# GNN kernel on one core: the exponentials move next to the messages, and the destination terms move over the gather ring

## The chip, the core and the metric

The kernel runs on one NeuronCore of a Trainium2 chip. The core has five engines that run side by side and wait for each other through semaphores: TensorE (PE in the profile, with its weight loads as PEld), VectorE (DVE), ScalarE (ACT), GpSimd (POOL) and SyncE (SP). The metric is the device time of one execution in microseconds, as the median of several executions.

## What is computed

Two graph layers over 6250 nodes and 100000 edges, sorted by destination. The change touches only the first, an attention layer with 8 heads of 64 columns:

```python
h = jax.nn.leaky_relu(feat @ W.T + b, negative_slope=NEG_SLOPE)   # feat: relu(layernorm(x))
e_src = jnp.sum(h * w_att_src, axis=-1)
e_dst = jnp.sum(h * w_att_dst, axis=-1)
e = jax.nn.leaky_relu(e_src[src] + e_dst[dst], negative_slope=NEG_SLOPE)
m = jax.ops.segment_max(e, dst, num_segments=N)
ex = jnp.exp(e - m[dst])
s = jax.ops.segment_sum(ex, dst, num_segments=N)
a = ex / s[dst] * dist
msg = h[src] * a[:, :, None]
out = jax.ops.segment_sum(msg, dst, num_segments=N)
```

The layer's output is added to x. The second layer (a mean over neighbours, two 512x512 products, a norm) reads the result. Destinations are drawn as 6250 times a uniform number squared, so the first nodes have many edges and the last few.

## The kernel before

The program has these stages, in order of time:

1. **Node stage** (to about 400 us): norm, product with W, head sums, for 49 tiles of 128 nodes. The table `h_tab` goes to HBM.
2. **Edge terms** (to 671 us): `ed_e` receives the destination term and `es_all` the source term of each edge and head, 6272 columns each. Both lie in the buffer `edf`.
3. **Maximum by destination** (671 to 755 us): VectorE adds `ed_e` to `es_all` in 13 groups (L1547, counted by semaphore `t_sum`), and then runs long scans over `fwd`, which is the same memory as `es_all` (L1562, L1565; `t_v` reaches 22 at the last one).
4. **Exponentials** (755 to 771 us): PE transposes back, DVE subtracts (L1617), ACT takes the exponential (L760), DVE multiplies into `coef` (L1612).
5. **Walk 0** (777 to 1862 us): the sum of messages, below.
6. **Walk 1** (1872 us to the end): the second layer, in the same manner, with its own operations.

Edges are handled in 784 tiles of 128 edges, or 392 pairs. In walk 0 each pair u goes through these steps:

- **Gather**: ScalarE copies two columns of indices into `idx_ring` (L750). GpSimd issues two indirect DMAs (L666), each of which brings 128 rows of 512 numbers of `h_tab` into slot u mod 8 of `g_ring`. A slot is free when VectorE and ScalarE have read it (semaphores `msg0`, `msg_act0`). SyncE passes on the landings as `in0` (L576).
- **Weigh**: each row times its eight coefficients goes to `msg`, slot u mod 5. VectorE takes 12 of the pair's 16 heads in one operation (L1631), ScalarE the other four in four (L773).
- **One-hots**: VectorE writes two 128x128 matrices (L1467), `oh_rest[0]` and `oh_rest[1]` (or `oh_first` for a node tile's first pair). Each may be overwritten only when its last product is done.
- **Products**: `add0` on PE multiplies each one-hot by the 512 message columns (L1090) and by the 9 columns of exponentials and a one (L1092), in plain fp32. The trace shows each product as two matmul instructions, each with a weight load.

The outer loop goes over 49 node tiles. A pair that straddles two node tiles is multiplied twice, so PE runs 439 pair steps for 392 pairs. When a node tile is done, VectorE makes the divisors (L1652, L1655), ScalarE divides (L785), VectorE adds x and takes moments (L1660, L1235), ScalarE takes the root and, a tile later, the normed rows (L790, L797). On ScalarE this stands ahead of the next pairs' L750 and L773, in program order.

In memory, `edf` (12544 columns) was freed and other buffers lie over it: `msg` from its start, and the first 4352 columns of `g_ring` over its end.

Of the kernel before, what the change touches and what calls it, by code (L numbers as in the profile page):

```python
# [13 lines left out]
F32 = mybir.dt.float32  # L14
# [4 lines left out]
ALU = mybir.AluOpType  # L19
# [31 lines left out]
EW = HEADS + 1  # L51
COUNT_STEPS, PLACE_STEPS = 8, 17
# [20 lines left out]
def gnn_kernel(nc, x, src, dst, dist, w0t, b0, att_src, att_dst, wst, wnt, bias, gamma, beta, out):  # L73
# [17 lines left out]
    with ctx:  # L91
# [25 lines left out]
        ex_buf = sb("ex_buf", [P, TILES * EW])  # L117
# [51 lines left out]
        with nc.sbuf_tensor("msg", [P, WEIGHED * GW], F32) as msg:  # L169
            pass  # L170
# [40 lines left out]
        ed_e = edf[:, 0:CHUNK]  # L211
        es_all = edf[:, CHUNK:2 * CHUNK]
        fwd = edf[:, CHUNK:2 * CHUNK]
# [12 lines left out]
        ex3 = ex_buf[:, :].rearrange("p (t h) -> p t h", h=EW)  # L226
# [459 lines left out]
        def _(act):  # L686
# [65 lines left out]
            act.wait_ge(t_v, 22)  # L752
# [13 lines left out]
            def weigh_act(u):  # L766

                act.wait_ge(in0, u + 1)
                if not isinstance(u, int) or u > AHEAD:
                    act.wait_ge(done_b0, u - WEIGHED + 1 + WORK)  # L770
                for h in range(HEADS - ACT_HEADS, HEADS):
                    col = DIM + h * HEAD_DIM
                    last = act.activation(msg[:, bass.ds((u % WEIGHED) * GW + col, HEAD_DIM)],  # L773
                                          g_ring[:, bass.ds((u % RING) * GW + col, HEAD_DIM)], ACT.Copy,
                                          scale=coef[:, bass.ds((2 * u + 1) * HEADS + h, 1)])
                last.then_inc(msg_act0, 1)

            def normalise0(d, k):

                act.wait_ge(f_rr, d + 1)  # L780
                wait(act, x1_out[k], 8 * (d - k))
                act.copy(rdeg[:, bass.ds(d, 1)], rr[k][:, HEADS:EW])
                for h in range(HEADS):
                    cols = slice(h * HEAD_DIM, (h + 1) * HEAD_DIM)
                    last = act.activation(hn[k][:, cols], ps[k][:, cols], ACT.Copy, scale=rr[k][:, h:h + 1])  # L785
                last.then_inc(f_w, 1)
# [143 lines left out]
        def _(pe):  # L930
# [158 lines left out]
            def add0(k, one_hot, u, t, start):  # L1089
                mm(ps[k][:, :], one_hot[:, :], msg[:, bass.ds((u % WEIGHED) * GW + t * DIM, DIM)],  # L1090
                   start=start, stop=True, skip_group_check=True)
                return mm(ps[2 + k][:, 0:EW], one_hot[:, :], ex_buf[:, bass.ds((2 * u + t) * EW, EW)],  # L1092
                          start=start, stop=True, skip_group_check=True)
# [120 lines left out]
        def _(dve):  # L1214
# [309 lines left out]
            dve.memset(coef[:, TILES * HEADS:], 0.0)  # L1524

# [100 lines left out]
            def weigh(u):  # L1626


                dve.wait_ge(in0, u + 1)
                heads = 2 * HEADS - ACT_HEADS  # L1630
                tt(msg[:, bass.ds((u % WEIGHED) * GW, heads * HEAD_DIM)].rearrange("p (a e) -> p a e", e=HEAD_DIM),  # L1631
                   g_ring[:, bass.ds((u % RING) * GW, heads * HEAD_DIM)].rearrange("p (a e) -> p a e", e=HEAD_DIM),
                   coef[:, bass.ds(2 * u * HEADS, heads)].unsqueeze(2).to_broadcast([P, heads, HEAD_DIM]),
                   ALU.mult).then_inc(msg0, 1)
# [13 lines left out]
            def divisors0(d, k, lo):  # L1648


                tile_done(dve, d + 1, lo, done_f0, done_b0)
                ts(r9[k][:, :], ps[2 + k][:, 0:EW], 0.5, None, ALU.max).then_inc(f_r9, 1)  # L1652
                dve.wait_ge(f_r9, d + 1)
                wait(dve, f_w, d - 1)
                dve.reciprocal(rr[k][:, :], r9[k][:, :]).then_inc(f_rr, 1)  # L1655
# [138 lines left out]
```

## Time and profile before

| | |
|---|---|
| median of 3 runs | 3071.42 us (3067.85 to 3073.43) |
| the profiled execution's own time | 3073.95 us |
| its span in the trace | 3072.1 us |
| walk 0, as a share of the span | 1085 us of 3072 |
| PE / DVE / ACT / POOL busy over the whole span | 2562.9 / 2221.4 / 1541.6 / 2041.6 us |

"Busy" counts the time in which an engine has an instruction running. Matmul ends are modelled, so what PE really takes is better read from the distance between two starts. An idle time is put down to what ended it; "issue" means that nothing the profile shows was waited for.

### The profile page before, as it was taken

Reading aid. Unit: us, or ns where it says so; the run is one execution under the profiler, and the core shown is the slowest. Engines: PE = TensorE matmul, PEld = TensorE weight load, DVE = VectorE, ACT = ScalarE, POOL = GpSimd, SP = SyncE. Lnnn points to the kernel's source line nnn. Section 1 sums busy time; section 2 is a strip of 40 time slices with the busy share of each in tenths; the row PEclk is TensorE's granted clock in tenths of the full one; section 3 lists DMA queues with packets and bytes.
Section 4 is the critical chain, followed back from the end, with each engine's and each line's share of the span. In section 5 each row is a group of like instructions: output and inputs, shape, how many; then the busy total and the mean of one; then the engine's idle time right before and its main releaser. Section 6 shows DMA issues by size and latency. Waiting matters only on the chain.

```text
span 3072.1 us, 73991 instructions
## 1 busy us (share of the span) xinstructions
PE 2562.9 (83%) x12252; PEld 1560.2 (51%) x12253; DVE 2221.4 (72%) x4830; ACT 1541.6 (50%) x4149; POOL 2041.6 (66%) x1976
## 2 busy tenths in 40 slices
PE   6887999982899999999999895767778888888887
PEld 3334889971455555555555453444444444445544
DVE  7785877889656666666666776666778777777775
ACT  2332000012555555555666665666677676666664
POOL 3455777761777777777777764777777766665551
PEclk9997999985999999999999997567899999999999
DMA  4554555531777777777787775777777776666663
GB/s 115 135 146 117 161 162 158 160 83 35 220 207 206 222 214 223 224 229 233 237 240 232 229 230 166 202 200 214 215 225 233 226 223 206 198 214 196 201 198 99
DMA packets 239590, 586.18 MB, mean 191 GB/s; under 512 B 66566, under 2 KB 66567, under 8 KB 239420
## 3 DMA queue, kind: packets, MB, share of 16 engines
q0 software_dynamic: 134848, 412.37, 47.1%
q10 hardware_dynamic: 71124, 148.93, 14.6%
q1 hardware_dynamic: 33576, 24.43, 2.9%
q8 instruction: 14, 0.23, 0.0%
q14 instruction: 28, 0.23, 0.0%
HBM read 532.07 MB, written 52.54 MB: 190 GB/s over the span
## 4 chain that ended last, share of the span: by engine, by line
PE 44%; issue 16%; DVE 14%; DMA 11%; DVEq 5%; POOL 4%; ACT 3%; ACTq 2%; POOLq 0%; SPq 0%
PE banks L1090 10%; PE banks L1126 9%; DMA g_ring<-h_tab,idx_ring 9%; PE banks L1033 6%; PE banks L1161 6%; PE banks L1170 5%; POOL g_ring L666 4%; PE banks L984 2%; DMA xt<-x 2%; DVE st L1235 1%; PE banks L1019 1%; PE banks L1092 1%; DVE edf L1506 1%; PE banks L1030 1%; DVE ohr_rest L1467 1%
## 5 line engine op out<-in xcount | busy, mean ns | idle before, releaser
L666 POOL DMA_INDIRECT g_ring<-h_tab,idx_ring x1568 | 1614.1, 1029 | 724.2 <-issue 417.3
L1090 PE MATMUL banks<-msg,oh_rest 128*128 x1560 | 855.8, 638 | 71.9 <-DVE oh_rest L1467 49.1
L773 ACT ACTIVATE msg<-g_ring,coef (+1 forms) x1572 | 418.3, 336 | 279.2 <-SPq L576 165.7
L1126 PE MATMUL banks<-ex_buf,ohr_rest 128*128 x780 | 412.4, 529 | 162.9 <-DVE ohr_rest L1467 162.0
L850 ACT ACTIVATE ex_buf<-g_ring (+1 forms) x393 | 415.3, 1057 | 167.2 <-SPq L582 126.1
L1092 PEld LDWEIGHTS banks<-ex_buf,oh_rest 128*128 128x128 f32 x1560 | 296.6, 190 | 373.5 <-issue 373.5
L1631 DVE TENSOR_TENSOR msg<-g_ring,coef (+1 forms) x393 | 377.5, 961 | 135.9 <-SPq L576 85.3
L1467 DVE TENSOR_SCALAR oh_rest<-iod,dst_e 128x128 f32<-128x128 f32 x780 | 236.2, 312 | 217.5 <-PE banks L1092 184.8
L647 POOL DMA_INDIRECT es_r<-es_tab,st_i x294 | 295.9, 1006 | 107.6 <-issue 87.4
L1709 DVE TENSOR_TENSOR coef<-g_ring,ex_buf (+1 forms) x393 | 272.0, 692 | 120.4 <-ACT banks L853 90.0
L1126 PE MATMUL banks<-coef,ohr_rest 128*128 x780 | 338.3, 434 | 0.0
L1126 PEld LDWEIGHTS banks<-ex_buf,ohr_rest 128*128 128x128 f32 x780 | 164.0, 210 | 329.3 <-issue 308.8
L1467 DVE TENSOR_SCALAR ohr_rest<-iod,dst_e 128x128 fp32r<-128x128 f32 x780 | 218.6, 312 | 150.6 <-PE banks L1126 111.6
L1033 PE MATMUL banks<-es,g_ring 128*128 128x200 bf16 x2940 | 300.3, 250 | 0.0
L1090 PEld LDWEIGHTS banks<-msg,oh_rest 128*128 128x128 f32 x1560 | 235.2, 190 | 88.2 <-issue 86.7
L1711 DVE TENSOR_TENSOR coef<-g_ring,banks (+1 forms) x393 | 267.0, 679 | 0.0
L1033 PEld LDWEIGHTS banks<-es,g_ring 128*128 128x128 bf16 x2940 | 259.8, 98 | 0.4
L853 ACT ACTIVATE banks<-g_ring (+1 forms) x393 | 230.7, 587 | 46.5 <-DVE coef L1711 46.0
L750 ACT COPY idx_ring<-src_e (+1 forms) x801 | 146.0, 184 | 157.9 <-issue 73.1
L1092 PE MATMUL banks<-ex_buf,oh_rest 128*128 x1560 | 222.7, 215 | 0.0
L745 ACT COPY ex_buf<-edf 128x512 f32<-128x512 f32 (+1 forms) x13 | 8.2, 632 | 400.7 <-DVE edf L1550 400.6
L1126 PEld LDWEIGHTS banks<-coef,ohr_rest 128*128 128x128 f32 x780 | 168.2, 216 | 43.3 <-issue 22.5
(199 smaller groups left out, 3196.4 us busy)
## 6 DMA issues: line engine op xcount, KB each, us to landing
ex_buf<-node_tab ACTq DMA_DIRECT2D x49, 512.0 KB
g_ring<-h_tab,idx_ring POOLq DMA_INDIRECT x1568, 3.8
xt<-x ACTq DMA_DIRECT2D x94, 256.0 KB, 3.4
ex_buf<-low_rows ACTq DMA_DIRECT2D x49, 320.0 KB
scan<-block_rows ACTq DMA_DIRECT2D x49, 320.0 KB
h_tab<-ho SPq DMA_DIRECT2D x49, 256.0 KB, 3.0
x_tab<-hn ACTq DMA_DIRECT2D x49, 256.0 KB, 4.6
h_tab<-ho ACTq DMA_DIRECT2D x49, 256.0 KB, 3.6
```

The lines of the kernel that those rows point to most:

```text
L647: pool.indirect_dma_start(es_r[k][:, c * HEADS:(c + 1) * HEADS], None, es_tab, bass.IndirectOffsetOnAxis(ap=st_i[k][:, c:c + 1], axis=0)). ...
L666: pool.indirect_dma_start(g_ring[:, k * GW + t * DIM:k * GW + (t + 1) * DIM], None, table, bass.IndirectOffsetOnAxis(ap=idx_ring[:, 2 * m ...
L773: last = act.activation(msg[:, bass.ds((u % WEIGHED) * GW + col, HEAD_DIM)], g_ring[:, bass.ds((u % RING) * GW + col, HEAD_DIM)], ACT.Copy ...
L850: act.activation(ring(hi_r, u, SPLIT, GW), ring(g_ring, u, RING, GW), ACT.Copy)
L1033: last = mm(o, ohv[k][q][:, edges], es3[:, (3 * q + m) * SPREAD:(3 * q + m + 1) * SPREAD], start=False, stop=(q == 1 and m == 2), skip_gro ...
L1090: mm(ps[k][:, :], one_hot[:, :], msg[:, bass.ds((u % WEIGHED) * GW + t * DIM, DIM)], start=start, stop=True, skip_group_check=True)
L1092: return mm(ps[2 + k][:, 0:EW], one_hot[:, :], ex_buf[:, bass.ds((2 * u + t) * EW, EW)], start=start, stop=True, skip_group_check=True)
L1126: last = mm(ps[k][:, :], one_hot[:, :], part[:, bass.ds((u % SPLIT) * GW + t * DIM, DIM)], start=start and part is hi_r, stop=True, skip_g ...
L1467: return ts(o, iod[k][:, :], dst_e[:, bass.ds(2 * u + t, 1)], None, ALU.is_equal)
L1631: tt(msg[:, bass.ds((u % WEIGHED) * GW, heads * HEAD_DIM)].rearrange("p (a e) -> p a e", e=HEAD_DIM), g_ring[:, bass.ds((u % RING) * GW, h ...
L1709: tt(lo_r[:, bass.ds(slot, DIM)], g_ring[:, bass.ds(raw, DIM)], hi_r[:, bass.ds(slot, DIM)].bitcast(F32), ALU.subtract)
L1711: tt(lo_r[:, bass.ds(slot + DIM, DIM)], g_ring[:, bass.ds(raw + DIM, DIM)], hi_p[:, bass.ds((u % 2) * DIM, DIM)], ALU.subtract).then_inc(l ...
```

## The change

Two things are changed.

- **Products of 256 and 265 columns.** A row of `msg` grows from 512 to 521 columns (`MT`): 512 message columns and then the 9 columns of exponentials and the one. ScalarE copies these from `ex_buf` for both tiles of a pair, one operation more per pair. `add0` multiplies the first 256 columns and then the other 265, instead of 512 and 9. Readers of the sums take heads 4 to 7 and the divisors from the second bank. VectorE now weighs heads 0 to 5 of each tile, and ScalarE heads 6 and 7 of each tile, instead of 12 heads in a row and the last four.
- **The halves of `edf` are swapped.** `es_all` and `fwd` lie first, `ed_e` lies at the end, over the gather ring. ScalarE stages the first eight pairs of indices when the last `ed_e` has been added (`t_sum` 13) and no longer after the last scan (`t_v` 22), and GpSimd's first 16 gathers follow them.

```diff
-        ex_buf = sb("ex_buf", [P, TILES * EW])
+        ex_buf = sb("ex_buf", [P, (TILES + 2) * EW])
...
-        with nc.sbuf_tensor("msg", [P, WEIGHED * GW], F32) as msg:
+        with nc.sbuf_tensor("msg", [P, WEIGHED * 2 * MT], F32) as msg:
...
-        ed_e = edf[:, 0:CHUNK]
-        es_all = edf[:, CHUNK:2 * CHUNK]
-        fwd = edf[:, CHUNK:2 * CHUNK]
+        es_all = edf[:, 0:CHUNK]
+        fwd = edf[:, 0:CHUNK]
+        ed_e = edf[:, CHUNK:2 * CHUNK]
...
-            act.wait_ge(t_v, 22)
+            act.wait_ge(t_sum, -(-TPC // 4))
             for u in range(RING):
                 stage(u, idx0)
...
-                for h in range(HEADS - ACT_HEADS, HEADS):
-                    col = DIM + h * HEAD_DIM
-                    last = act.activation(msg[:, bass.ds((u % WEIGHED) * GW + col, HEAD_DIM)],
-                                          g_ring[:, bass.ds((u % RING) * GW + col, HEAD_DIM)], ACT.Copy,
-                                          scale=coef[:, bass.ds((2 * u + 1) * HEADS + h, 1)])
+                act.copy(msg[:, bass.ds((u % WEIGHED) * 2 * MT, 2 * MT)].rearrange("p (t c) -> p t c", t=2)[:, :, DIM:MT],
+                         ex_buf[:, bass.ds(2 * u * EW, 2 * EW)].rearrange("p (t c) -> p t c", t=2))
+                for t in range(2):
+                    for h in range(HEADS - ACT_HEADS // 2, HEADS):
+                        last = act.activation(msg[:, bass.ds((u % WEIGHED) * 2 * MT + t * MT + h * HEAD_DIM, HEAD_DIM)],
+                                              g_ring[:, bass.ds((u % RING) * GW + t * DIM + h * HEAD_DIM, HEAD_DIM)],
+                                              ACT.Copy, scale=coef[:, bass.ds((2 * u + t) * HEADS + h, 1)])
...
             def add0(k, one_hot, u, t, start):
-                mm(ps[k][:, :], one_hot[:, :], msg[:, bass.ds((u % WEIGHED) * GW + t * DIM, DIM)],
+                at = (u % WEIGHED) * 2 * MT + t * MT
+                mm(ps[k][:, 0:HALF], one_hot[:, :], msg[:, bass.ds(at, HALF)],
                    start=start, stop=True, skip_group_check=True)
-                return mm(ps[2 + k][:, 0:EW], one_hot[:, :], ex_buf[:, bass.ds((2 * u + t) * EW, EW)],
+                return mm(ps[2 + k][:, 0:HALF + EW], one_hot[:, :], msg[:, bass.ds(at + HALF, HALF + EW)],
                           start=start, stop=True, skip_group_check=True)
```

On TensorE, in the loop of walk 0 over a node tile's pairs, one pair step stands like this before (ISA rows compute addresses; line numbers are those of each kernel):

```order
398 L1090 ISA [waits hot_a0,msg_act0,msg0]
399 L1090 MATMUL banks<-msg,oh_rest 128x512
400 L1092 ISA
401 L1092 MATMUL banks<-ex_buf,oh_rest 128x9
402 L1090 ISA [waits hot_b0]
403 L1090 MATMUL banks<-msg,oh_rest 128x512
404 L1092 ISA
405 L1092 MATMUL banks<-ex_buf,oh_rest 128x9
```

And like this in the changed kernel:

```order
398 L1097 ISA [waits hot_a0,msg_act0,msg0]
399 L1097 MATMUL banks<-msg,oh_rest 128x256
400 L1099 ISA
401 L1099 MATMUL banks<-msg,oh_rest 128x265
402 L1097 ISA [waits hot_b0]
403 L1097 MATMUL banks<-msg,oh_rest 128x256
404 L1099 ISA
405 L1099 MATMUL banks<-msg,oh_rest 128x265
```

The waits and the number of products are the same; the columns are divided otherwise, and nothing reads `ex_buf` any more.

On ScalarE, in the same loop, one pair stands like this before:

```order
118 L750 COPY idx_ring<-src_e 128x2
119 L768 REGISTER_ALU
120 L770 REGISTER_ALU [waits in0]
121 L773 ISA [waits done_b0]
122 L773 ISA x2
123 L773 ACTIVATE msg<-g_ring,coef 128x64
124 L773 ISA x2
125 L773 ACTIVATE msg<-g_ring,coef 128x64
```

And like this in the changed kernel, where the copy of 2x9 columns stands ahead of the four activations, behind the same waits:

```order
118 L752 COPY idx_ring<-src_e 128x2
119 L770 REGISTER_ALU
120 L772 REGISTER_ALU [waits in0]
121 L773 ISA [waits done_b0]
122 L773 ISA
123 L773 COPY msg<-ex_buf 128x2x9
124 L777 ISA x2
125 L777 ACTIVATE msg<-g_ring,coef 128x64
```

On ScalarE, ahead of walk 0, the staging of the first eight pairs stands in the same place as before, with another wait. Before:

```order
95 L747 COPY scan<-banks 128x128 [waits t_tr]
96 L750 COPY idx_ring<-src_e 128x2 [waits t_v]
97 L750 COPY idx_ring<-src_e 128x2 x7
98 L756 DMA xt<-x 128x512 x2
99 L760 ACT_TABLE_LOAD
```

In the changed kernel:

```order
95 L749 COPY scan<-banks 128x128 [waits t_tr]
96 L752 COPY idx_ring<-src_e 128x2 [waits t_sum]
97 L752 COPY idx_ring<-src_e 128x2 x7
98 L758 DMA xt<-x 128x512 x2
99 L762 ACT_TABLE_LOAD
```

## Rows read from the trace of the kernel before

**Rows 1.** Busy (x instructions) of PE, PEld, DVE, ACT, POOL in three stretches; granted clock, DMA share, GB/s.

```profile
777.00:1862.00 1085.00, 995.78 (x3512) 553.63 (x3511) 719.51 (x1646) 623.59 (x2471) 808.60 (x768) 1.00 0.75 222
1880.00:2100.00 220.00, 158.85 (x360) 92.12 (x361) 149.32 (x344) 142.96 (x259) 168.50 (x170) 0.64 0.71 203
2340.00:2480.00 140.00, 113.09 (x372) 63.89 (x371) 110.00 (x257) 98.47 (x178) 104.47 (x105) 0.96 0.76 228
```

**Rows 2.** Gathers alone (L666) in three stretches of walk 0: POOL busy, clock, DMA.

```profile
855.00:955.00 100.00, 76.23 (x79) 1.00 0.71 204
...
1355.00:1455.00 100.00, 78.05 (x73) 1.00 0.78 236
...
1755.00:1862.00 107.00, 60.41 (x57) 1.00 0.66 201
```

**Rows 3.** The gathers by their line: ns least/median/most over both walks.

```profile
L666 POOL DMA_INDIRECT g_ring<-h_tab,idx_ring x1568: 940/946/1714, 755.6 to 3013.9; - x196
```

**Rows 4.** Timeline of PE in walk 0: start us, us, operation.

```profile
1499.45 0.59 PE L1090 MATMUL banks<-msg,oh_rest 128*128 x1
1499.88 0.28 PE L1092 MATMUL banks<-ex_buf,oh_rest 128*128 x2
1500.02 1.10 PE L1090 MATMUL banks<-msg,oh_rest 128*128 x2
1500.96 0.28 PE L1092 MATMUL banks<-ex_buf,oh_rest 128*128 x2
```

**Rows 5.** Timeline, POOL and DVE, at two places of walk 0.

```profile
881.49 0.94 POOL L666 DMA_INDIRECT g_ring<-h_tab,idx_ring  x1 [0.30 <-issue]
881.75 0.96 DVE L1631 TENSOR_TENSOR msg<-g_ring,coef  x1 [0.51 <-SPq L576]
...
1430.74 0.96 DVE L1631 TENSOR_TENSOR msg<-g_ring,coef  x1
1430.94 1.58 POOL L666 DMA_INDIRECT g_ring<-h_tab,idx_ring  x1 [0.31 <-issue]
```

**Rows 6.** Timeline of one late node tile with four pairs: PE, DVE, ACT.

```profile
1838.83 1.12 PE L1090 MATMUL banks<-msg,oh_first 128*128 x2
...
1848.61 0.28 PE L1092 MATMUL banks<-ex_buf,oh_rest 128*128 x2
...
1851.17 1.12 PE L1090 MATMUL banks<-msg,oh_first 128*128 x2
...
1853.73 0.21 DVE L1655 RECIPROCAL rr<-r 128x9 f32<-128x9 f32 x1
...
1854.08 1.74 ACT L785 ACTIVATE hn<-banks,rr 128x64 f32<-128x64 f32 x8
...
1857.74 1.06 ACT L773 ACTIVATE msg<-g_ring,coef  x4 [0.36 <-issue]
...
1859.49 1.06 ACT L773 ACTIVATE msg<-g_ring,coef  x4 [0.35 <-issue]
```

**Rows 7.** A small copy on ScalarE by its line: ns least/median/most.

```profile
L750 ACT COPY idx_ring<-src_e x801: 173/187/240, 754.5 to 3038.4; - x156, 128x2 int32<-128x2 int32 x5
```

**Rows 8.** Timeline of the stretch ahead of walk 0 and of its start.

```profile
706.56 13.22 DVE L1565 TENSOR_TENSOR_SCAN edf<-same,edf 128x6272 f32<-128x6272 bf16 x1
...
755.63 0.94 POOL L666 DMA_INDIRECT g_ring<-h_tab,idx_ring  x1 [79.10 <-ACT idx_ring L750]
...
776.57 2.07 PE L1090 MATMUL banks<-msg,oh_first 128*128 x2 [7.88 <-DVE oh_first L1467]
...
784.82 0.96 DVE L1631 TENSOR_TENSOR msg<-g_ring,coef  x1 [0.22 <-issue]
...
786.61 0.98 POOL L666 DMA_INDIRECT g_ring<-h_tab,idx_ring  x1 [2.89 <-DVE msg L1631]
```

**Rows 9.** Timeline of the end of walk 0: the last gather, and walk 1's first.

```profile
1839.65 1.38 POOL L666 DMA_INDIRECT g_ring<-h_tab,idx_ring  x1 [0.30 <-issue]
...
1872.19 1.01 POOL L666 DMA_INDIRECT g_ring<-h_tab,idx_ring  x1 [31.16 <-DMA h_tab<-ho]
```

More of the change, by code:

```diff
@@ L51 @@
 EW = HEADS + 1
+MT = DIM + EW
+HALF = DIM // 2
 COUNT_STEPS, PLACE_STEPS = 8, 17
@@ L225, in gnn_kernel @@
         ones_b = scan[0:96, spare + DIM // 2:spare + DIM // 2 + P // 2].bitcast(BF16)
-        ex3 = ex_buf[:, :].rearrange("p (t h) -> p t h", h=EW)
+        ex3 = ex_buf[:, 0:TILES * EW].rearrange("p (t h) -> p t h", h=EW)
         s_w = sem("s_w"); s_row = sem("s_row"); s_ec = sem("s_ec"); s_dist = sem("s_dist"); s_ds = sem("s_ds"); s_w1 = sem("s_w1")
@@ L783, in normalise0 @@
                 for h in range(HEADS):
-                    cols = slice(h * HEAD_DIM, (h + 1) * HEAD_DIM)
-                    last = act.activation(hn[k][:, cols], ps[k][:, cols], ACT.Copy, scale=rr[k][:, h:h + 1])
+                    bank = ps[k] if h < HEADS // 2 else ps[2 + k]
+                    col = h % (HEADS // 2) * HEAD_DIM
+                    last = act.activation(hn[k][:, h * HEAD_DIM:(h + 1) * HEAD_DIM], bank[:, col:col + HEAD_DIM], ACT.Copy,
+                                          scale=rr[k][:, h:h + 1])
                 last.then_inc(f_w, 1)
@@ L1524, in _ @@
             dve.memset(coef[:, TILES * HEADS:], 0.0)
+            dve.memset(ex_buf[:, TILES * EW:], 0.0)
             by_group = "p (c j h) -> p j c h"
@@ L1629, in weigh @@
                 dve.wait_ge(in0, u + 1)
[L1630 to L1634, printed above, removed]
+                heads = HEADS - ACT_HEADS // 2
+                width = heads * HEAD_DIM
+                tt(msg[:, bass.ds((u % WEIGHED) * 2 * MT, 2 * MT)].rearrange("p (t c) -> p t c", t=2)[:, :, 0:width]
+                   .rearrange("p t (a e) -> p t a e", e=HEAD_DIM),
+                   g_ring[:, bass.ds((u % RING) * GW, GW)].rearrange("p (t c) -> p t c", t=2)[:, :, 0:width]
+                   .rearrange("p t (a e) -> p t a e", e=HEAD_DIM),
+                   coef[:, bass.ds(2 * u * HEADS, 2 * HEADS)].rearrange("p (t a) -> p t a", t=2)[:, :, 0:heads]
+                   .unsqueeze(3).to_broadcast([P, 2, heads, HEAD_DIM]), ALU.mult).then_inc(msg0, 1)
             def hot_first(walk, d, u, k, bufs, ready, done):
@@ L1651, in divisors0 @@
                 tile_done(dve, d + 1, lo, done_f0, done_b0)
-                ts(r9[k][:, :], ps[2 + k][:, 0:EW], 0.5, None, ALU.max).then_inc(f_r9, 1)
+                ts(r9[k][:, :], ps[2 + k][:, HALF:HALF + EW], 0.5, None, ALU.max).then_inc(f_r9, 1)
                 dve.wait_ge(f_r9, d + 1)
```

## The prediction

> **What bounds the kernel now.** I read the busy table by stage first, then the gathers by stretch, then the timeline of a steady part and of a late node tile.
>
> Walk 0 takes 1085 us, and in it the table shows PE busy for 996, at a granted clock of 1.00 [rows 1]. That looks like a PE-bound stage, but it overstates. A pair step on PE costs twice 1.08 us: from one 9-column product to the next it is 1500.96 - 1499.88 [rows 4]. With 439 steps that is 951 us of 1085. The reader should also see the other row of that table: POOL, 809 us busy with 768 gathers [rows 1]. Each gather is followed by 0.30 us in which nothing is waited for [rows 5], so GpSimd's own sequence is 1.053 + 0.30 = 1.36 us a gather, 2.71 us a pair, and 768 of them are 1040 us. GpSimd is nearer to being the bound than PE for most of the walk.
>
> The gathers by stretch say where this holds [rows 2]. At 855 to 955 us there are 79 gathers in 100 us at 0.965 us each (76.23 / 79), at 1355 to 1455 there are 73 at 1.069. In both, busy time and 0.30 us a gather add up to the whole stretch: GpSimd never pauses. In the last stretch 57 gathers cost only 60.4 + 17 us of the 86 that they span, up to the last one near 1840 [rows 9]: here GpSimd is held back, by slots of the ring that come free late. So the walk has two parts. To about 1455 us GpSimd sets the pace, and after it the chain of PE, VectorE and ScalarE does. By the square law of the destinations, node tile d starts near pair 391 x sqrt(d / 48.8): the first 21 tiles hold 256 pairs, the other 28 hold 136, or 4.86 each. That boundary is where the counts of gathers put 1455 us.
>
> Why is a gather longer than its median of 0.946 us, up to 1.714 [rows 3]? The timeline shows it. A gather issued 0.20 us after the start of VectorE's weighing took 1.58 us; one issued 0.26 us before that start took 0.94 [rows 5]. The first ends 0.82 us after the weighing does, and so do the others that I looked at. GpSimd's work waits for that operation to end when it falls behind its start. The excess over the median is a matter of phase between two engines.
>
> **The change, part by part.**
>
> *The products.* PE loses nothing in columns: 512 + 9 or 256 + 265 are the same 521. What goes is the exposure of the weight loads behind a product of 9 columns. One instruction of 512 columns takes 0.43 us (1499.45 to 1499.88), the four of a tile 1.08 [rows 4]. By columns alone, at 0.84 ns each (0.43 / 512), a tile would be 2 x 521 x 0.84 = 0.875 us. The other bound is the longer reading of the same product, 0.94 us for two instructions (1500.02 to 1500.96) [rows 4], which gives 0.94 x 521 / 512 = 0.96. Weight loads that lie under 0.43 us of columns should lie under half of that too, so I take the value near the lower end, 0.90 a tile, and **1.80 us a pair step in place of 2.16**.
>
> TensorE: Matmul & The Clock Gate (the Trainium skill), section Back-to-back issue gap, gives 518 cycles for 512 columns, 262 for 256 and about 60 for anything to 64. By it a tile before would be 0.96 us and after 0.89, a gain of 0.15 us a step where the rows give 0.36; the measured 1.08 contradicts its value for the narrow product with a weight load of its own.
>
> *ScalarE.* It gets one copy of 18 columns a pair. The nearest row is a copy of 2 columns at 0.187 us [rows 7]. Bounds are 0.10 (the next operation starts before it ends) and 0.30 (with its address computation); I take 0.22. The four activations stay. A pair of ScalarE then costs 1.97 in place of 1.75 (1857.74 to 1859.49, [rows 6]). Under the gathers' pace of 2.6 this is hidden. In late tiles it is not; that is counted below.
>
> *VectorE.* The same 768 elements in one operation, cut as 2 x 384 and not as one run: 0.96 us as before [rows 5]. Zero, and if the cut cost up to 0.1 us the pace of 2.6 a pair would still hide it.
>
> *The early gathers.* They can now go out from about 704 us in place of 755.63 [rows 8]. But the first weighing waits for SyncE's signal after its weight loads, not for a gather, and the 17th gather waits for a slot. Before, GpSimd ran through its 16, got a few further and then stood for 2.89 us with a full ring until 786.61 [rows 8]. A head start in front of a queue that fills anyway is worth nothing: **zero**. If there were no such stop it would be 2 us. On the way the 16 gathers meet three scans of 13.2 us each, of which one starts at 706.56 [rows 8], and some thirty small operations on VectorE that are on the path. If each of the 14 gathers that fall there delayed one of these by 0.1 us, that is 1.4 us lost.
>
> SBUF — State Buffer (the Trainium skill), section SBUF: two separate sides, says that VectorE and GpSimd share a port pair, that an operation with two SBUF inputs takes it for its whole length against GpSimd's reads, and that the other blocks fully. The weighing is such an operation and [rows 5] agree. By it a gather issued during a scan would take up to 13 us, which hurts nobody at that time.
>
> **The sum, on the profiled execution (3073.95 us, of which 3072.1 is the span; it lies 2.5 us over the median).**
>
> 1. Start of the walk. PE runs at half clock there: 2.07 us for the two wide products of the first tile [rows 8], over about three steps. What frees the slot at 786.61 is the fourth weighing, which follows PE. Saved: 3 x 0.4 = 1.2 us.
> 2. 786.6 to 1455 us, 490 gathers, GpSimd's pace. PE's speed does not count here by itself. Its use is that it catches up sooner after each node tile: a boundary costs PE one step more and 1.5 us of waits. It made that up at 2.6 - 2.16 = 0.44 us a pair, so over 8 pairs, and will at 2.6 - 1.8 = 0.8, so over 4. While it lags, weighings drift over the starts of gathers; when it keeps up, they start with the landing, in the good phase of the first pair in [rows 5]. Mean duration over the six stretches is 463.8 us / 453 = 1.024 (first and last in [rows 2]), an excess of 0.078 us over the median. I halve it: 0.039 x 490 = 19 us. Bounds: 0, and all of it, 38 us.
> 3. 1455 to 1861 us, 28 late tiles, 406 us, 14.3 us each. With four pairs a tile takes 12.34 us (1838.83 to 1851.17, [rows 6]); that is five steps of 2.16 and 1.5 of waits. With PE at 1.80 it would be 10.5, but ScalarE takes over. From the end of a tile's last pair but one (1848.61 + 0.28) VectorE serially weighs, makes one-hots and divisors (1853.73), ScalarE divides (1854.08), takes a root, issues two DMAs, and only then weighs the third pair of the new tile, until 1858.80: 9.9 us, and 10.1 with the copy. Each further pair is 1.97, and the last product 1.80. So a tile of four takes 10.1 + 1.8 = 11.9, and one of n takes 11.9 + 1.97 (n - 4). At 4.86 this is 13.6 in place of 14.3, times 28: 19 us; I take 17, since tiles of six and more may be held by gathers at 2.6 a pair. Bounds: 0, and the gathers' own floor, 272 x 1.25 = 340, so 66 us.
> 4. The last step: 0.4 us. Walk 1 starts when the last rows are stored [rows 9] and keeps its length; nothing in it is changed.
>
> Together 1.2 + 19 + 17 + 0.4 = 38 us: 3036 against 3073.95, and **3034 us** against the median.
>
> **The rivals.**
>
> *A. No gain: the phase stays as bad and ScalarE takes all of the rest.* For it: GpSimd never pauses before 1455, and 9.9 us of each late tile are not PE's. Against it: before 955 us, where tiles are long, the gathers are at 0.965 already. Then 1 to 6 us are saved, 3066 to 3071. Chance 0.11. Next to it a small gain of 6 to 16 us, if only one of the two terms comes at a quarter: 0.07.
>
> *B. More: nearly all excess goes and late tiles run at the gathers' pace.* Terms of 35 and 45 us give 3071 - 82 = 2990. For it speaks that VectorE's part of the 9.9 us begins at PE's signals and could shrink too. Against it, that most of it is serial on VectorE and ScalarE. Chance 0.13.
>
> *C. Slower: the new phase is the bad one.* With PE out of the way every weighing starts at a fixed time after a landing, and a landing at a fixed time after a gather's issue. If that time puts the start less than 0.5 us ahead of a gather's issue, one gather of each pair is longer by some 0.5 us: 392 x 0.5 = 196, less the 82 that the excess costs now (0.107 x 768), so 114 us slower, near 3185. It decides when the mean duration goes over 1.053 + 38 / 768 = 1.10. Against it: the good pair of [rows 5] is from a time when VectorE waited for the landing. Chance 0.09.
>
> *D. PE's clock falls.* In walk 1 PE is granted 0.64 where it has long pauses and 0.96 where they are shorter [rows 1]. In the changed walk 0 it streams 1.75 us of each 2.6. At 0.8 a step is 2.25 us, still below 2.6, so the first part would not notice, but each late tile would take 0.45 us more: 13 us of the gain. It is in the range, not a case of its own.
>
> **How the numbers follow.** The forecast (a gain of 16 to 61 us, 3010 to 3055) has 0.60, A 0.11 with the small gain 0.07, B 0.13, C 0.09. A measurement of this kernel tells about 0.2%, 6 us. Faster: 0.60 + 0.07 + 0.13 = 0.80; same 0.11; slower 0.09. The range from 3000 to 3064 holds the forecast, the small gain, two thirds of B and a little of A.
>
> **What the changed profile would show.** Right: products of a tile 0.90 us apart in steady state; gathers at a mean near 1.01 us to 1400 us; VectorE waiting for SyncE's landings more than for PE; late tiles of four pairs near 11.9 us with PE waiting for ScalarE's messages; first gathers at 704 us and again a stop of GpSimd near 785; walk 1 as long as before. Wrong: a mean gather duration at or over 1.05, a clock in walk 0 below 0.9, or products still 1.08 us apart.

## The result, and the profile after

| | kernel before | changed kernel |
|---|---|---|
| median | 3069.12 us (3061.26 to 3073.43, 7 runs) | 3054.25 us (3046.56 to 3066.23, 7 runs) |
| the profiled execution's own time / span | 3073.95 / 3072.1 us | 3063.71 / 3061.9 us |
| walk 1's first gather in the trace | 1872.19 us | 1856.39 us |

The ratio is 0.9954, with a 95% interval from 0.9938 to 0.997: some 14 us faster. The forecast was 38 us, at 3034; the measured time lies in the range given, near its upper end.

The busy table by stage, to be laid beside [rows 1] (busy us and count of PE, PEld, DVE, ACT, POOL; granted clock, DMA share, GB/s):

```profile
777.00:1846.00 1069.00, 882.01 (x3509) 630.30 (x3507) 712.54 (x1645) 703.72 (x2857) 801.13 (x766) 1.00 0.75 223
1880.00:2100.00 220.00, 167.03 (x381) 95.26 (x381) 152.45 (x347) 143.16 (x260) 168.21 (x171) 0.63 0.71 203
2340.00:2480.00 140.00, 113.20 (x366) 63.98 (x364) 107.80 (x250) 96.55 (x175) 98.39 (x99) 0.95 0.73 221
```

PE gave up 114 us of busy time in walk 0, at the same granted clock of 1.00. ScalarE rose by 80, the copies. POOL stands at 801 for 809, and the walk is only some 16 us shorter: PE's 114 us are mostly not on the path.

The step on PE came out as forecast. In the timeline of a steady part, the second products of two tiles:

```profile
1508.34 0.61 PE L1099 MATMUL banks<-msg,oh_rest 128*128 x2
...
1509.22 0.61 PE L1099 MATMUL banks<-msg,oh_rest 128*128 x2
```

0.88 us a tile, 1.76 a pair. The new copy on ScalarE, by its line (ns least/median/most):

```profile
L773 ACT COPY msg<-ex_buf x393: 190/207/264, 771.4 to 1845.2; - x195, 128x18 f32<-128x18 f32 x2
```

The gathers alone in three stretches, to be laid beside [rows 2]:

```profile
855.00:955.00 100.00, 76.19 (x78) 1.00 0.72 205
...
1355.00:1455.00 100.00, 77.74 (x74) 1.00 0.76 232
...
1755.00:1846.00 91.00, 50.40 (x48) 1.00 0.66 200
```

A gather takes 0.977 and 1.051 us in the first two, where it took 0.965 and 1.069. The bad phase is still met. This gather starts 0.20 us behind the start of a weighing:

```profile
1499.77 0.96 DVE L1640 TENSOR_TENSOR msg<-g_ring,coef  x1 [0.46 <-issue]
...
1499.97 1.58 POOL L668 DMA_INDIRECT g_ring<-h_tab,idx_ring  x1 [0.30 <-ACT msg L777]
```

To see where the 16 us came from I took the start of all 784 gathers of walk 0 from both traces. The table gives some of them, and for three parts of the walk the mean duration and GpSimd's stops (idle time beyond the 0.30 us behind each gather):

| gathers | before: mean us, stops us | after: mean us, stops us | the lead of after at the end of the part |
|---|---|---|---|
| 22 to 200 | 1.013, 0 | 0.998, 0 | 6.2 us (4.4 at gather 50) |
| 200 to 480 | 1.059, 0 | 1.048, 0 | 9.1 us |
| 480 to 784 | 1.074, 19.1 | 1.075, 12.6 | 15.0 us |

So of the lead 3.4 us are there at gather 22, 5.7 come from shorter gathers up to gather 480 (near 1394 us), and 5.9 from fewer stops in the late tiles. The run with the new products alone (below) repeats the last two, with 6.4 and 5.5 us.

Where a gather starts says when GpSimd was free, and not yet when the pair was worked on. I therefore also counted the weighings. Pair 240 is weighed 3.3 us after its second gather has ended on GpSimd, in both kernels, and pair 360 only 18 us after: in the late tiles the ring fills up. From the weighing of pair 240 to that of pair 391 it takes 450.9 us before and 443.6 us after, so the late tiles are worth 7.3 us there.

### The profile page after: what moved, and what is told of

It reads as the page before. It is cut to its first block, busy times and chain, and to the rows that moved or that the text cites. A ratio compares the mean times of both kernels' runs of the same rounds, so it can differ in the third digit from the quotient of the medians.

```text
span 3061.9 us, 74775 instructions
## 1 busy us (share of the span) xinstructions
PE 2456.1 (80%) x12252; PEld 1639.7 (54%) x12253; DVE 2216.2 (72%) x4831; ACT 1623.5 (53%) x4542; POOL 2070.7 (68%) x1976
## 4 chain that ended last, share of the span: by engine, by line
PE 35%; issue 18%; DMA 14%; DVE 12%; POOL 11%; DVEq 4%; ACT 3%; ACTq 2%; SPq 0%; POOLq 0%
PE banks L1133 9%; DMA g_ring<-h_tab,idx_ring 8%; POOL es_r L649 6%; PE banks L1168 6%; PE banks L1177 5%; PE banks L1097 5%; POOL g_ring L668 5%; PE banks L1099 4%; PE banks L990 2%; DMA xt<-x 2%; DMA st_i<-src_g 2%; DMA es_r<-es_tab,st_i 2%; DVE st L1242 1%; DVE ohr_rest L1474 1%; DVE coef L1722 1%
## 5 line engine op out<-in xcount | busy, mean ns | idle before, releaser
L668 POOL DMA_INDIRECT g_ring<-h_tab,idx_ring x1568 | 1644.2, 1049 | 683.8 <-issue 428.7
L1097 PE MATMUL banks<-msg,oh_rest 128*128 x1560 | 503.3, 404 | 162.1 <-DVE oh_rest L1474 82.2
L1099 PE MATMUL banks<-msg,oh_rest 128*128 x1560 | 476.0, 386 | 0.0
L1097 PEld LDWEIGHTS banks<-msg,oh_rest 128*128 128x128 f32 x1560 | 264.6, 189 | 342.8 <-issue 316.1
L1474 DVE TENSOR_SCALAR oh_rest<-iod,dst_e 128x128 f32<-128x128 f32 x780 | 228.9, 306 | 156.6 <-PE banks L1099 123.5
L1099 PEld LDWEIGHTS banks<-msg,oh_rest 128*128 128x128 f32 x1560 | 295.8, 190 | 42.1
L752 ACT COPY idx_ring<-src_e (+1 forms) x801 | 146.0, 184 | 103.4 <-issue 87.5
```

Source lines behind the costliest of these rows:

```text
L668: pool.indirect_dma_start(g_ring[:, k * GW + t * DIM:k * GW + (t + 1) * DIM], None, table, bass.IndirectOffsetOnAxis(ap=idx_ring[:, 2 * m ...
L1097: mm(ps[k][:, 0:HALF], one_hot[:, :], msg[:, bass.ds(at, HALF)], start=start, stop=True, skip_group_check=True)
L1099: return mm(ps[2 + k][:, 0:HALF + EW], one_hot[:, :], msg[:, bass.ds(at + HALF, HALF + EW)], start=start, stop=True, skip_group_check=True)
L1474: return ts(o, iod[k][:, :], dst_e[:, bass.ds(2 * u + t, 1)], None, ALU.is_equal)
```

## The experiments

All ratios are to the kernel before, which ran beside each on the same chip. The unknowns were: which of the two edits pays; whether the collision of gather and weighing is what GpSimd loses; what hides PE's gain; what ScalarE's copy costs.

**One edit alone.** The products, with `edf` laid out as before:

```diff
-        es_all = edf[:, 0:CHUNK]
-        fwd = edf[:, 0:CHUNK]
-        ed_e = edf[:, CHUNK:2 * CHUNK]
+        ed_e = edf[:, 0:CHUNK]
+        es_all = edf[:, CHUNK:2 * CHUNK]
+        fwd = edf[:, CHUNK:2 * CHUNK]
...
-            act.wait_ge(t_sum, -(-TPC // 4))
+            act.wait_ge(t_v, 22)
```

> The changed kernel with the halves of edf as before and the first gathers after the last scan (t_v 22): the products alone. Theory 1 (the early gathers are worth nothing, because GpSimd stops with a full ring anyway): within 2 us of the changed kernel, so 13 to 17 us faster than before. Rival (the early start is what was gained, since the gathers set the pace of the walk): 0 to 5 us faster than before only.

And the same edit the other way, put into the kernel before, whose products stay as they are:

> The kernel before with only the halves of edf swapped and the gathers after t_sum 13. Theory 1: 0 to 3 us faster than before (walk 0 begins 1.5 us earlier in the changed trace, because SyncE's signal came 1.4 us earlier). Rival: most of the changed kernel's gain, 10 us or more. In the trace three gathers of about 13 us beside the three scans, and the scans at 13.2 to 13.3 us as before.

Measured: the products alone 3053.59 against 3067.41 us, ratio 0.9952 (0.9935 to 0.9968); the early gathers alone 3068.06, ratio 0.9998 (0.9987 to 1.0008). The products are the whole gain. With the early gathers alone GpSimd's later pace is the one before (1.011, 1.060, 1.074 us a gather in the three parts, 19.1 us of stops), although its trace too reaches gather 22 earlier than the kernel before, by 2.6 us. So the 3.4 us at the start can't be put down to the products.

**No collision.** The weighing reads the coefficients of each pair from PSUM, where VectorE puts them one pair ahead with a small copy. The gathers read SBUF and the table as before. In the changed kernel:

```diff
+        coef_p = banks[2][:, 0:16 * 2 * HEADS]
...
+            def lift(u):
+                copy(coef_p[:, bass.ds((u % 16) * 2 * HEADS, 2 * HEADS)],
+                     coef[:, bass.ds(2 * u * HEADS, 2 * HEADS)]).then_inc(t_v, 1)
...
             def weigh(u):
+                dve.wait_ge(t_v, u + 23)
...
-                   coef[:, bass.ds(2 * u * HEADS, 2 * HEADS)].rearrange("p (t a) -> p t a", t=2)[:, :, 0:heads]
+                   coef_p[:, bass.ds((u % 16) * 2 * HEADS, 2 * HEADS)].rearrange("p (t a) -> p t a", t=2)[:, :, 0:heads]
...
+                lift(u + 1)
```

> The changed kernel, in which VectorE copies a pair's 16 coefficients to PSUM (one small copy a pair more) and weighs from there, so that the weighing has one input in SBUF and one in PSUM. Theory 1 (a gather waits for an operation with two SBUF inputs): gathers of walk 0 at a mean of 0.95 to 0.97 us in place of 1.05, only the few beside the addition of x longer; pace to gather 480 1.25 to 1.27 us; 30 to 45 us faster than the changed kernel, 3010 to 3025. Rival (long gathers come from the load on the DMA queues and meet the weighing by chance): mean stays 1.04 or more, and the extra copy makes it 0 to 15 us slower than the changed kernel.

And the same in the kernel before:

> The same move of the coefficients to PSUM in the kernel before. Theory 1 (GpSimd sets the pace in the first two thirds, PE is close behind): gathers at 0.95 to 0.97 us, but PE with 2.16 us a step and 1.5 us a node tile then holds the later part, so 15 to 30 us faster than before, and the distance to the run with narrower products grows from 15 to 25 us or more. Rival (DMA load): no faster than before.

Measured: in the changed kernel 3057.37 us, ratio 0.996 (0.9946 to 0.9975); in the kernel before 3084.48 against 3067.41, ratio 1.0061 (1.0037 to 1.0085). Both times miss what was expected: the first is no faster than the changed kernel, the second 17 us slower than the kernel before. But the collision is gone in both. In the timeline of the changed kernel with PSUM, a gather that starts 0.34 us into a weighing is no longer held:

```profile
1206.43 0.96 DVE L1646 TENSOR_TENSOR msg<-g_ring,banks  x1 [0.39 <-issue]
...
1206.77 0.95 POOL L669 DMA_INDIRECT g_ring<-h_tab,idx_ring  x1 [0.30 <-issue]
```

The gathers alone from 800 to 1400 and from 1400 to 1800 us, first in the changed kernel, then in the changed kernel with PSUM:

```profile
800.00:1400.00 600.00, 462.50 (x451) 1.00 0.74 218
1400.00:1800.00 400.00, 302.94 (x282) 1.00 0.78 238
```

```profile
800.00:1400.00 600.00, 444.64 (x468) 1.00 0.76 226
1400.00:1800.00 400.00, 250.46 (x264) 1.00 0.75 223
```

Up to 1400 us 468 gathers go out and not 451, at 0.950 us each and not 1.025. After it each is still cheap (0.949), but only 264 go out for 282. What holds them there is named by the group of gathers in walk 0 (count, busy, mean ns, then the idle time before them and what ended it), first of the changed kernel and then of the one with PSUM:

```profile
L668 POOL DMA_INDIRECT g_ring<-h_tab,idx_ring x766 | 801.7, 1047 | 247.8 <-issue 197.2 <-ACT idx_ring L752 24.7 <-DVE msg L1640 22.0
```

```profile
L669 POOL DMA_INDIRECT g_ring<-h_tab,idx_ring x767 | 729.8, 951 | 323.6 <-issue 169.0 <-DVE msg L1646 110.5 <-ACT idx_ring L753 38.0
```

The stops behind VectorE's weighings rise from 22 to 110 us. At gather 480 this kernel leads the changed one by 24.8 us (1369.03 for 1393.87), and at gather 783 it is 3.7 us behind it (1828.36 for 1824.66). Some 11 of the 24.8 us are gathers that had only run ahead into the ring, since the weighing of pair 240 leads by 13.8 us. The price that I see is VectorE's extra copy, 0.17 us a pair in the serial chain of the late tiles, where a tile of four pairs takes 12.6 to 13.3 us in place of 12.0 to 12.7. In the kernel before the same copy makes it 12.9 to 13.5, for 12.2 to 12.9.

The pair of runs tells a second thing. With gathers that nothing lengthens, the products are worth 3084.48 - 3057.37 = 27 us; with gathers that the weighing holds, 14. In the traces the narrower products gain 15.3 us from gather 22 to 480 where gathers are free, and 5.7 where they are held: there GpSimd's lengthened sequence hid the rest of what PE gave. From gather 480 on it is 12.1 for 5.9 us, with the extra copy in both chains; what makes that difference isn't shown.

**ScalarE's share.** Two heads of a pair on ScalarE and 14 on VectorE in place of four and 12, and then six and 10:

```diff
-ACT_HEADS = 4
+ACT_HEADS = 2
```

> The changed kernel with two heads of a pair on ScalarE and 14 on VectorE, in place of 4 and 12. Theory S (late node tiles are paced by ScalarE, whose pair takes 1.9 to 2.05 us): a pair on ScalarE falls by 0.48 us, late tiles of five pairs from 14.5 to 13.3 us, 10 to 25 us faster than the changed kernel. Rival V (VectorE's chain paces them): the weighing grows from 0.96 to about 1.1 us, late tiles grow by 0.1 to 0.2 us a pair, 5 to 25 us slower.

> The changed kernel with six heads on ScalarE and 10 on VectorE. Theory S: ScalarE's pair at 2.4 to 2.5 us, so late tiles of five pairs 17 us and more, 40 to 80 us slower than before. Rival V: the weighing at 0.8 us relieves VectorE and lengthens fewer gathers, the same or faster than the changed kernel.

Measured: with two heads 3054.55 against 3070.53 us, ratio 0.9947 (0.9926 to 0.9967), the same as the changed kernel; with six 3116.18, ratio 1.0147 (1.0123 to 1.017), some 60 us slower than it and 46 slower than the kernel before. So neither expectation for two heads came true, and for six heads the time is that of theory S. With two heads a late tile of four pairs takes 11.5 to 12.3 us and GpSimd's stops there fall from 12.6 to 2.1 us, but the weighing is 1.10 us long and lengthens the gathers to 1.076 and 1.095 us in the second and third part (for 1.048 and 1.075). One gives what the other takes. With six heads GpSimd never stops in the first part; then it does, for 15 us in the second part and 90 in the third, which fits ScalarE's longer pair.

**The copy of the 9 columns left out** but for the first five pairs and the last tiles, so that the sums of exponentials are wrong and only the time counts:

```diff
-                act.copy(msg[:, bass.ds((u % WEIGHED) * 2 * MT, 2 * MT)].rearrange("p (t c) -> p t c", t=2)[:, :, DIM:MT],
-                         ex_buf[:, bass.ds(2 * u * EW, 2 * EW)].rearrange("p (t c) -> p t c", t=2))
+                if isinstance(u, int):
+                    act.copy(msg[:, bass.ds((u % WEIGHED) * 2 * MT, 2 * MT)].rearrange("p (t c) -> p t c", t=2)[:, :, DIM:MT],
+                             ex_buf[:, bass.ds(2 * u * EW, 2 * EW)].rearrange("p (t c) -> p t c", t=2))
```

> The changed kernel, but the exponentials are copied next to the messages for the first five pairs only and old ones are used afterwards, so the sums of exponentials are other numbers; everything else runs as in the changed kernel. It prices the copy on ScalarE. Theory S: 0.22 to 0.25 us a pair less in some 136 late pairs, 10 to 30 us faster than the changed kernel. Rival V: within 4 us of it.

Measured: 3050.09 us, ratio 0.9931 (0.9912 to 0.9951). The copies are 80 us of ScalarE's time and 4 to 7 us of the kernel's; the intervals of the two ratios overlap, so even that is not certain. The gathers stay at 1.050 and 1.075 us.

**Half of PE's work left out**, the first product of each edge tile but a node tile's first, so that heads 0 to 3 are summed over a few edges only:

```diff
-                mm(ps[k][:, 0:HALF], one_hot[:, :], msg[:, bass.ds(at, HALF)],
-                   start=start, stop=True, skip_group_check=True)
+                if start:
+                    mm(ps[k][:, 0:HALF], one_hot[:, :], msg[:, bass.ds(at, HALF)],
+                       start=start, stop=True, skip_group_check=True)
```

> The changed kernel without the product of the first 256 columns, except for the first tile of each node tile: heads 0 to 3 are summed over a few edges only, and PE's pair step falls from 1.76 to about 0.9 us, half again as much as the change took off. Theory G (GpSimd's own sequence, lengthened by VectorE's operations, paces the walk also in the late tiles, and PE hardly counts any more): 0 to 5 us faster than the changed kernel. Rival P (PE is still in the chain of the late tiles): another 10 to 25 us faster. Rival K (an idler PE is granted a lower clock): 0 to 5 us slower, clock of walk 0 below 0.9.

Measured: 3079.43 against 3067.45 us, ratio 1.0038 (1.0017 to 1.0059). With much less to do on PE the kernel is 12 us slower than the one before and 25 slower than the changed one, which none of the three expectations allowed; only the low clock of rival K came. Walk 0 in its busy table, and its gathers alone:

```profile
777.00:1862.00 1085.00, 735.66 (x1839) 426.19 (x1837) 697.29 (x1634) 698.54 (x2835) 834.82 (x764) 0.74 0.73 219
```

```profile
800.00:1400.00 600.00, 468.08 (x434) 0.68 0.71 209
1400.00:1800.00 400.00, 312.48 (x285) 0.80 0.78 237
```

Two things changed at once: the granted clock fell to a mean of 0.74, and the gathers grew to 1.079 and 1.096 us. The phase got worse, not better. Which part of that the clock has in it, this run can't say. But PE is hardly on the path of the late tiles any more: those of four pairs take 11.6 to 12.7 us, close to the 12.0 to 12.7 of the changed kernel, with half of the products gone.

**A shorter weighing.** VectorE weighs heads 0 to 3 of each tile only, ScalarE its four of the pair as before. Heads 4 and 5 are left out and stay zero, so this is a test and not a kernel to use; `msg` is filled once with zeros before the walk.

```diff
+            dve.memset(msg[:, :], 0.0)
...
-                heads = HEADS - ACT_HEADS // 2
+                heads = HEADS // 2
```

> The changed kernel with VectorE weighing heads 0 to 3 of each tile only (8 of the pair's 16 heads, 0.66 us in place of 0.96); heads 4 and 5 are left out and stay zero, for which one fill of msg, some 5 us, stands ahead of walk 0. Theory G: fewer gathers fall behind the start of a weighing and each waits less, mean 1.00 to 1.02 in place of 1.05 in all parts of the walk, 20 to 35 us faster than the changed kernel after the 5 us of the fill. If only VectorE's own chain counted: gathers as long as before to gather 480, and a gain of late tiles alone, 5 to 12 us.

Measured: 3027.13 us, ratio 0.9872 (0.9847 to 0.9897), 27 us faster than the changed kernel, as theory G said. The weighing takes 0.695 us (0.962 in the changed kernel), and the gathers 0.964, 0.994 and 0.998 us in the three parts. A shorter operation is hit by fewer gathers (183 for 294) and holds those it hits for less.

**PSUM where GpSimd is the bound, SBUF where VectorE is.** The coefficients come from PSUM in node tiles 0 to 15 only; VectorE's loop over node tiles is cut in two at 16 for it:

```diff
             def weigh(u):
+                if lifted[0]:
+                    dve.wait_ge(t_v, u + 23)
...
+                own = (coef_p[:, bass.ds((u % 16) * 2 * HEADS, 2 * HEADS)] if lifted[0] else
+                       coef[:, bass.ds(2 * u * HEADS, 2 * HEADS)])
...
-            node_tiles(dve, tile0, 4)
+            for d in range(4):
+                tile0(d, d % 2)
+            for first, past in ((2, 8), (8, NT // 2 - 1)):
+                lifted[0] = first == 2
+                with dve.Fori(first, past) as j:
+                    tile0(2 * j, 0)
+                    tile0(2 * j + 1, 1)
+            for d in range(NT - 3, NT):
+                tile0(d, d % 2)
```

> The changed kernel with the coefficients weighed from PSUM in node tiles 0 to 15 only, and from SBUF after. If gathers that are not held up are worth their time exactly where GpSimd paces the walk: gather 400 about 20 us earlier than in the changed kernel, late tiles as in it, so 15 to 25 us faster, 3028 to 3040. If the pace is set by something else that only looked shorter in the first part, it ends within 5 us of the changed kernel.

The same with the cut at tile 24, `((2, 12), (12, NT // 2 - 1))`:

> Coefficients from PSUM in node tiles 0 to 23 in place of 0 to 15. Where tiles hold six pairs, the small copy on VectorE costs about what the undisturbed gathers gain: within 5 us of the run with 16 tiles, rather slower.

And the cut at 16 together with two heads on ScalarE:

> Coefficients from PSUM in node tiles 0 to 15, and two heads on ScalarE in place of four. In the first part the longer weighing no longer lengthens gathers; in the late part tiles were 12.1 in place of 12.4 us with two heads: 3 to 10 us faster than the run with 16 tiles and four heads, 3030 to 3037. If VectorE's chain takes over in the first part, 0 to 10 us slower.

Measured, cut at 16: 3039.75 us, ratio 0.9894 (0.9873 to 0.9914), at the slow end of what was expected. Cut at 24: 3050.87, ratio 0.9951 (0.9934 to 0.9968), 11 us slower where 5 were expected at most, so the extra copy already costs more than it saves in tiles 16 to 23. Cut at 16 with two heads: **3024.91 against 3067.45 us, ratio 0.9857 (0.9834 to 0.9881)**, the fastest of all that compute the whole result, some 43 us under the kernel before and 29 under the changed one, and faster than expected. Its gathers alone:

```profile
800.00:1400.00 600.00, 448.03 (x467) 1.00 0.76 226
1400.00:1800.00 400.00, 309.97 (x282) 1.00 0.78 240
```

In the first part they go out as freely as with PSUM everywhere (467 and 468), and in the second 282 go out and not 264. There each is 1.099 us long again, but the stops are only 4.4 us.

## Why the prediction was right and wrong

**PE's step: right.** 1.76 us a pair for the 1.80 taken, with the 0.875 a tile by columns being the bound that it came to. What went is the time that the 9-column product cost beyond its columns. The Trainium skill (TensorE: Matmul & The Clock Gate, Back-to-back issue gap) gives its cycles for a product by itself and says that for few columns they count too little, as the weight loads are not in them. The prediction's estimate from them, with each instruction counted twice because 512 columns take 0.43 us here, gives 0.89 us for the tile after, and the trace has 0.88; for the tile before it gives 0.96, and the rows have 1.08, which is no contradiction, as the prediction had it, but the case that the section excepts. So the saving is 0.40 us a step and not 0.15.

**ScalarE's copy, VectorE's operation: right.** 0.207 us for 0.22, and 0.96 for 0.96. A pair on ScalarE takes 1.90 to 2.06 us (starts of L752 at 1507.73, 1509.63, 1511.54, and the late ones at 1818.70 and 1820.76 below), for 1.97.

**The early gathers: right.** The first goes out at 705.78 us and GpSimd stops again with a full ring, for 2.08 us instead of 2.89:

```profile
705.78 0.94 POOL L668 DMA_INDIRECT g_ring<-h_tab,idx_ring  x1 [29.85 <-ACT idx_ring L752]
707.03 12.92 POOL L668 DMA_INDIRECT g_ring<-h_tab,idx_ring  x1 [0.30 <-issue]
...
783.17 0.95 POOL L668 DMA_INDIRECT g_ring<-h_tab,idx_ring  x1 [2.08 <-DVE msg L1640]
```

The run with this edit alone gained nothing, as forecast.

**That GpSimd is the bound to about 1455 us, and why its gathers are long: right, and shown.** I added up, over all gathers, what each takes over 0.946 us, and put it down to the operation that VectorE was in when the gather started. Before it is 83.0 us, of which 76.6 meet the weighing (270 of 767 gathers) and 4.4 the addition of x (23); in the changed kernel it is 77.5, of which 68.7 meet the weighing (294 of 765). With the coefficients in PSUM, 0.1 us meets it, though 272 gathers start in a weighing, and the one-hots, which have one input in SBUF, cost 0.9 us over 190 gathers. The Trainium skill (SBUF — State Buffer, SBUF: two separate sides) ties the lock to two inputs in SBUF; the PSUM runs agree. It also says that of the two the one that starts later "fully blocks". That holds here for GpSimd only. In the first pair of [rows 5], which the prediction called agreeing, the weighing starts 0.26 us into a gather and takes 0.96 us all the same, and the 282 weighings that do so in the trace before take 0.958 us on average, the other 111 0.967. The count of weighings above puts the end of this part near 1400 us, where the ring begins to fill, a little ahead of the 1455 of the prediction.

**Term 2, "I halve the excess": the step that failed.** It rested on a chain of thought without a row of its own: PE catches up sooner, so weighings start with the landing, so in the good phase. PE does catch up sooner. VectorE's waits in walk 0 ahead of the one-hots, for a product to end, fell from 184.8 to 123.5 us, and those ahead of the weighing, for SyncE's landings, rose from 83.7 to 127.9, as these rows of the two kernels say (before, then after):

```profile
L1631 DVE TENSOR_TENSOR msg<-g_ring,coef x390 | 374.8, 961 | 134.3 <-SPq L576 83.7 <-issue 46.1
L1467 DVE TENSOR_SCALAR oh_rest<-iod,dst_e 128x128 f32<-128x128 f32 x780 | 236.2, 312 | 217.5 <-PE banks L1092 184.8 <-issue 27.4
```

```profile
L1640 DVE TENSOR_TENSOR msg<-g_ring,coef x390 | 375.3, 962 | 186.8 <-SPq L578 127.9 <-issue 57.1
L1474 DVE TENSOR_SCALAR oh_rest<-iod,dst_e 128x128 f32<-128x128 f32 x778 | 228.3, 306 | 155.7 <-PE banks L1099 123.5 <-issue 26.8
```

But the phase did not follow. Over a third of the gathers start inside a weighing in both kernels (0.35 and 0.38), and a pair's weighing takes 0.96 of its 2.7 us, which is 0.36: about what chance would give. The run with half of PE's products left out speaks against the chain of thought too. VectorE's waits for products were down to 101.0 us there and those for landings up to 192.3, and the gathers were longest; the clock had changed as well, so it is no clean test. The term gave 5.7 us (gathers 22 to 480 took 616.4 us before and 610.7 after) where 19 were taken; the lower bound of 0 was nearer. The mean from 800 to 1400 us is 1.025 us (462.50 / 451) where 1.01 was named as the sign. I took the good pair of [rows 5], from a time in which VectorE waited for a landing, as evidence of what waiting does; one pair of rows does not show that.

**Term 3, the late tiles: mis-sized, 6 to 7 us for 17.** Tiles of four, five and six pairs take 12.0 to 12.7, 14.3 to 14.9 and 16.4 to 17.0 us, for 12.2 to 12.9, 14.6 to 15.2 and mostly 16.9 to 17.2 before, where the forecast's formula gives 11.9, 13.9 and 15.8. The serial part on VectorE and ScalarE is as forecast. What fails is the last addend of 11.9, "the last product 1.80". One tile of four shows it:

```profile
1807.65 0.61 PE L1099 MATMUL banks<-msg,oh_rest 128*128 x2
...
1810.68 0.69 PE L1097 MATMUL banks<-msg,oh_first 128*128 x2 [0.51 <-issue]
...
1818.05 0.35 ACT L777 ACTIVATE msg<-g_ring,coef  x1 [0.16 <-issue]
...
1818.66 0.69 PE L1097 MATMUL banks<-msg,oh_rest 128*128 x2 [0.84 <-issue]
1818.70 0.19 ACT L752 COPY idx_ring<-src_e  x1 [0.29 <-issue]
...
1820.07 0.61 PE L1099 MATMUL banks<-msg,oh_rest 128*128 x2
1820.76 0.19 ACT L752 COPY idx_ring<-src_e  x1 [0.27 <-issue]
...
1822.99 0.69 PE L1097 MATMUL banks<-msg,oh_first 128*128 x2 [0.22 <-issue]
```

From the end of the last pair but one of the tile before (1807.65 + 0.61) to ScalarE's last message of the third pair (1818.05 + 0.35) it is 10.14 us, for 10.1 in the forecast. But then PE starts 0.26 us later, and its step takes 2.02 us from its first start to its last, modelled, end (1818.66 to 1820.68). That is 2.28 and not 1.80: 1.80 is the distance of two starts in a full stream, and here PE had run dry. Over the 25 late tiles that I measured so, the three pieces are 10.26, 0.26 and 2.02 us, and over 26 tiles before 10.07, 0.26 and 2.33. So a tile of four gained 0.3 us on PE and gave 0.2 of it back to the copy on ScalarE. The 0.48 us that are missing in the formula are 13 us over 28 tiles, about all that term 3 lacks. A slip stands beside it: 406 us over 28 tiles are 14.5 each and not 14.3.

The gathers are not what held the late tiles on the whole. GpSimd's sequence in this part is 2 x (1.075 + 0.303) = 2.76 us a pair, which is 416 us for the 151 pairs of the count above, and these took 443.6.

**The start: 3.4 us for 1.2, in part luck.** PE's first product is 1.4 us earlier in the changed trace, and PE is at its lower clock level to about 778.8 us there and to 782.7 before (the granted clock is 0.50 from 773 to 778 us in both, and 1.00 and 0.50 from 780 to 782). Both are so with the early gathers alone too, where nothing was gained (775.15 us for the first product, and the lower level to about 779.1).

**Walk 1: right.** Its granted clocks are within 0.01 of those before. In the two profiled executions it differs by some 6 us in length (1205.5 after, 1200.0 before), for which nothing in the change accounts; over all the traces of this record it runs from 1188 to 1207 us. The ratio of the medians (14 us) and the lead at walk 1's start (16 us) agree.

**The rivals.** The small gain of 6 to 16 us is what happened, and it had 0.07. Its condition, "only one of the two terms comes at a quarter", is near to that: the two came at 0.3 and about 0.4. The time lies in the range given because the range made room for a small gain, and not because terms 2 and 3 were right. Rival C, slower by a bad phase, didn't come with this change, though its mechanism is real: the run with half of PE's products left out ends 12 us slower than before, with a mean gather of 1.093 us, near the 1.10 given as the point of decision. Rival D, the falling clock, is seen in the same run and not in the changed kernel.

**Open.** Why the phase settles where it does is not known; chance describes it, and nothing here derives it. That VectorE's extra copy is what holds the late tiles with PSUM is argued from its place and length, and from the gain when it is left out there, which is also a gain of fewer waits; the two weren't taken apart. Nor was the share of the falling clock in the run with half of the products.

## What to carry to other kernels

When an engine's sequence fills a stretch without a gap, read what one of its instructions takes over its own minimum, and which operation of another engine it overlaps, before forecasting a gain from any third engine: here the remedy was an operand in PSUM, not a faster PE. A step that an engine begins after a wait is to be priced from its release to its end (2.28 us here), and not by the distance of two starts in a full stream (1.76 us). And a remedy that costs a serial operation belongs only in the stages where its engine has time: the same edit was worth nothing over the whole walk and some 15 us in the first 16 node tiles.

## What the runs showed of the hardware

- An indirect gather that starts beside a long scan on VectorE with two inputs in SBUF is held for all of it: three gathers, one for each of the three scans, took 12.92, 13.82 and 13.01 us. The scans keep the 13.22 us that they took before, and so does nearly every other operation of VectorE in that stretch; the one delay of note is 0.21 us:

```profile
727.80 13.82 POOL L668 DMA_INDIRECT g_ring<-h_tab,idx_ring  x1 [0.30 <-issue]
741.93 13.01 POOL L668 DMA_INDIRECT g_ring<-h_tab,idx_ring  x1 [0.30 <-issue]
```

```profile
705.97 13.22 DVE L1573 TENSOR_TENSOR_SCAN edf<-same,edf 128x6272 f32<-128x6272 bf16 x1
```

- A gather that starts 0.1 to 0.8 us into a weighing ends 0.81 to 0.83 us after it, in all 378 cases of the two traces. The weighing isn't held by a gather that started first.
- One operand in PSUM is enough to end this: 0.950 us a gather from 800 to 1400 us, and 0.946 is the median of all in [rows 3].
- PE's granted clock stays at 1.00 where PE is busy for 882 of 1069 us, and falls to 0.64 (777 to 1000 us) and 0.80 (1400 to 1800 us) when half of the products are left out and PE has long pauses: 1.00 is the level of 2.4 GHz, and the lower means are times at 1.2 GHz mixed in. Taking work off PE while it wasn't the bound has so cost it its clock here.
- A 9-column fp32 product is anything but free. It cost 1.08 - 2 x 0.43 = 0.22 us a tile, beside 2 x 0.43 for 512 columns; behind 256 others the same columns cost no more than columns do (0.88 us for 521). That the cost was weight loads with nothing to lie under is my reading; no run takes it apart.
